# The last head group's token halves in reverse order, with a new interleaving of the attention and 64-key mask products

## The diff under test

Group 7 takes its half 1 before its half 0. Everything that counted halves by `2 * g + half` now looks up the place of the half in the new order (`PLACE`). The maxima of (7, 1) get a third buffer. The string of the order is a new one with the same number of each letter. The mask product pair changes from widths 128 and 64 to widths 64 and 64: the second product's last row now masks the queries 0 to 62 for the upper 64 keys, for which the two tables are loaded by 11 small DMAs instead of 4. The row DMAs of the last but one half are issued ahead of the loads of the first 4-bit weights.

```diff
+        HALVES = [(g, half) for g in range(NG - 1) for half in range(2)] + [(NG - 1, 1), (NG - 1, 0)]
+        PLACE = {at: n for n, at in enumerate(HALVES)}
+        STEPS = [(g, half, j) for g, half in HALVES for j in range(4 * half + 4)]
...
-                     "svksskdsvsksvvskksssvksskvsksskvssksvtksskssskkssvskskdssvkvkntvkkvkkdxvvkvkkvkkvkvkkkyzvkkkvvvv"
+                     "vskssvvsskksvsksskssksvsskkssvsksnkvtkksssddkvksdskvksvxvkskvskvkskvsksksvktkykkvkkvkkvdvkkzvvvv"
                      "do")
...
             for b in range(2):
                 rows = slice(64 * b, 64 * b + 64)
-                sp.dma_start(mask_sb[rows], mask.rearrange("(s k) n -> k s n", s=2)).then_inc(ld_tab, 16)
-                sp.dma_start(picks_sb[rows], ident.rearrange("(s k) n -> k s n", s=2)).then_inc(ld_tab, 16)
+                for dst, src in ((mask_sb, mask), (picks_sb, ident)):
+                    sp.dma_start(dst[rows, 0, :], src[0:SUB, :]).then_inc(ld_tab, 16)
+                    sp.dma_start(dst[64 * b:64 * b + SUB - 1, 1, :], src[SUB:P - 1, :]).then_inc(ld_tab, 16)
+            last_rows = slice(SUB - 1, P, SUB)
+            for dst, src in ((mask_sb[last_rows, 1, :], mask[0:1, :].broadcast_to([2, P])),
+                             (picks_sb[last_rows, 1, 0:SUB], ident.rearrange("(o a) b -> o (a b)", o=1)[:, 0:SUB * (P + 1):P + 1].broadcast_to([2, SUB])),
+                             (picks_sb[last_rows, 1, SUB:], ident[0:1, SUB:].broadcast_to([2, SUB]))):
+                sp.dma_start(dst, src, allow_slow_non_contiguous=True).then_inc(ld_tab, 16)
...
-            for g in range(NG):
-                for half in range(2):
-                    if g == NG - 1 and half == 1:
-                        sp.dma_start(shift_sb[:], shifts).then_inc(ld_shift, 16)
-                        sp.wait_ge(v_ringed, NG)
-                        load_tile(0, 0)
-                        load_words(1, 1)
-                    if g or half:
-                        put_rows(g, half)
-            sp.wait_ge(pv_step, STEP_AT[NG - 1, 0, 0])
+            for n, (g, half) in enumerate(HALVES):
+                if n:
+                    put_rows(g, half)
+                if n == len(HALVES) - 2:
+                    sp.dma_start(shift_sb[:], shifts).then_inc(ld_shift, 16)
+                    sp.wait_ge(v_ringed, NG)
+                    load_tile(0, 0)
+                    load_words(1, 1)
+            sp.wait_ge(pv_step, STEP_AT[NG - 1, 1, 0])
...
                     if diag:
-                        for s, cols in ((0, P), (1, SUB)):
-                            last = nc.tensor.matmul(dst[:, w - cols:w], picks_b[rows, s, :], mask_b[rows, s, P - cols:P], start=False, stop=(s == 1))
+                        for s in range(2):
+                            own = slice(w - P + SUB * s, w - SUB + SUB * s)
+                            last = nc.tensor.matmul(dst[:, own], picks_b[rows, s, :], mask_b[rows, s, SUB * s:SUB * s + SUB], start=False, stop=(s == 1))
...
-                if at[0] == 3 and g == NG - 1:
+                if (g, half, at[0]) == (NG - 1, 1, 4):
                     pool.wait_ge(w1_full, 1)
                     nc.gpsimd.tensor_tensor(w_full[:], w_full[:], w_scales[0][:], ALU.mult).then_inc(w1_scaled, 1)
```

More of the change, by code:

```diff
@@ L155, in build @@
         m_b = view(199.25, 4 * GH, f16).rearrange("p (i a) -> p i a", i=4)
-        m_neg = [view(199.5 + h / 8, 4 * GH, f16).rearrange("p (i a) -> p i a", i=4) for h in range(2)]
+        m_neg = [view(199.5 + h / 16, 4 * GH, f16).rearrange("p (i a) -> p i a", i=4) for h in range(3)]
         r_den = [view(199.75 + u / 16, 4 * GH, f32).rearrange("p (i a) -> p i a", i=4) for u in range(2)]
@@ L172, in build @@
         skips = small("skips", [P, DC, SUB])
+        TABS = 13
         ld_tab, tables_made = sem("ld_tab"), sem("tables_made")
@@ L221, in build, with turned_maxima, maxima_slot @@
         BESIDE_VALUES = [BEHIND[at:at + 2] for at in range(0, len(BEHIND), 2)]
-        def maxima_slot(half, k):
+        def turned_maxima(g, half):
+            return m_neg[2 if (g, half) == (NG - 1, 1) else half]
+        def maxima_slot(g, half, k):
             i, key, _, heads = SEARCH[half][k]
-            dst = m_b[:, i - 4, :] if key else m_neg[i // 4][:, i % 4, :]
+            dst = m_b[:, i - 4, :] if key else turned_maxima(g, half)[:, i % 4, :]
             r, b = heads[0]
             return dst[:, b:GH:2] if len(heads) == 2 else dst[:, 2 * r + b:2 * r + b + 1]
-        STEPS = [(g, half, j) for g in range(NG) for half in range(2) for j in range(4 * half + 4)]
+        HALVES = [(g, half) for g in range(NG - 1) for half in range(2)] + [(NG - 1, 1), (NG - 1, 0)]
+        PLACE = {at: n for n, at in enumerate(HALVES)}
+        STEPS = [(g, half, j) for g, half in HALVES for j in range(4 * half + 4)]
         STEP_AT = {step: n for n, step in enumerate(STEPS)}
@@ L248, in build @@
         RING = 3
[L250 to L254, removed]
-                     "svksskdsvsksvvskksssvksskvsksskvssksvtksskssskkssvskskdssvkvkntvkkvkkdxvvkvkkvkkvkvkkkyzvkkkvvvv"
+        ATTENTION = ("kkntsssksskskskssssvskkssvsskvvsskskssvskssksvsksksvsksksskssvtkssksssvsskksssnvssksvvtkskssskss"
+                     "vsksksvsskssksvvksssvssksdkvskssvskskssvtkssksvsksskkssnssksvdsksksvvtsksskssvsskksvskssksvssvkk"
+                     "sssvskkssvtksdsksdvsksskvsskksssvskksnsssvdkssksvvtsksskssvsskksvsksvssvskkssvskskssvsskksvtskds"
+                     "svsksskvsskkssskvsskssksvnvsssvtskssksksvskkssvsvsskkssvskssksdvkskssvkssdsksvtkskssvskskssksvnk"
+                     "sssksskvvtssksksssvsksskvsskvvsssksksdvkssskvsskskdvssksvtksskssvssksksksvsnksvvtskkssvskssskkss"
+                     "vskssvvsskksvsksskssksvsskkssvsksnkvtkksssddkvksdskvksvxvkskvskvkskvsksksvktkykkvkkvkkvdvkkzvvvv"
                      "do")
@@ L261, in out_beside, with before @@
                 return None
-            return (g, 0) if half else (g - 1, 1)
+            return HALVES[PLACE[g, half] - 1]
+        def before(g, half):
+            return PLACE[g - 1, half] + 1
         OUTS = 2 * NG - 1
@@ L267, in attention_order @@
             groups = range(NG)
-            halves = [(g, half) for g in groups for half in range(2)]
             streams = {
-                "k": iter([("keys", g, half, j, u) for g, half in halves for j in range(4 * half + 4) for u in exp_units(half, j)]),
-                "v": iter([("values", g, half, j) for g, half in halves for j in range(4 * half + 4)]),
-                "s": iter([("search", g, half, k) for g, half in halves for k in range(len(SEARCH[half]))
+                "k": iter([("keys", g, half, j, u) for g, half in HALVES for j in range(4 * half + 4) for u in exp_units(half, j)]),
+                "v": iter([("values", g, half, j) for g, half in HALVES for j in range(4 * half + 4)]),
+                "s": iter([("search", g, half, k) for g, half in HALVES for k in range(len(SEARCH[half]))
                            if g or (half, k) not in EARLY_UNITS]),
                 "n": iter([("negate", g, 1) for g in groups]),
-                "t": iter([("turn", g, half) for g, half in halves if g or half]),
-                "d": iter([("divide", n // 2, n % 2) for n in range(OUTS)]),
-                "o": iter([("out", NG - 1, 1)]),
+                "t": iter([("turn", g, half) for g, half in HALVES if g or half]),
+                "d": iter([("divide", g, half) for g, half in HALVES[:-1]]),
+                "o": iter([("out", *HALVES[-1])]),
                 "x": iter([("weights", 0, 0)]), "y": iter([("weights", 1, 0)]), "z": iter([("weights", 2, 0)])}
@@ L788, in turn_maxima @@
                 for i in range(4):
-                    last = nc.tensor.transpose(dst[0:GH, i * P:(i + 1) * P], m_neg[half][:, i, :], ident_h[:])
+                    last = nc.tensor.transpose(dst[0:GH, i * P:(i + 1) * P], turned_maxima(g, half)[:, i, :], ident_h[:])
                 last.then_inc(ring_full, 1)
@@ L825, in keys @@
                         g0, half0 = out_beside(*EXP_STEP[e - 2])
-                        pe.wait_ge(o_copied, 2 * g0 + half0 + 1)
+                        pe.wait_ge(o_copied, PLACE[g0, half0] + 1)
                 lo, hi = query_cols(half, j)
@@ L834, in keys @@
                     g0, half0 = out_beside(g, half, j)
-                    pe.wait_ge(o_kept, 2 * g0 + half0 + 1)
+                    pe.wait_ge(o_kept, PLACE[g0, half0] + 1)
                     for b in range(4):
@@ L847, in values @@
                     if n:
-                        pe.wait_ge(o_kept, 2 * g + half)
+                        pe.wait_ge(o_kept, PLACE[g, half])
                 pe.wait_ge(exp_done, EXP_TO[n])
@@ L858, in turn_out @@
             def turn_out(g, half, n):
-                pe.wait_ge(o_kept, 2 * g + half + 1)
+                pe.wait_ge(o_kept, PLACE[g, half] + 1)
                 bank = ring_slot(n)
@@ L1181, in _ @@
             norm_stage(1)
-            act.wait_ge(ld_tab, 6 * 16)
```

(25 more changed lines are left out.)

## The computation

```
def _L1_attn_ref(x, wq, wk, wv, wo):
    q, k, v = (proj(wq), proj(wk), proj(wv))        # 32 heads of 16
    q = _apply_rope(q, sin, cos)
    k = _apply_rope(k, sin, cos)
    scores = jnp.einsum('bnth,bnsh->bnts', q, k) * (1.0 / math.sqrt(h))
    scores = jnp.where(causal, scores, -jnp.inf)
    attn = jax.nn.softmax(scores, axis=-1)
    out = jnp.einsum('bnts,bnsh->bnth', attn, v)
    return jnp.einsum('btc,dc->btd', out, wo)
```

## The kernel as it stood

| | |
|---|---|
| time, median of 3 runs | 837.18 us (836.85 to 837.58) |
| profiled execution, its own time | 835.33 us |
| span of the profiled execution | 833.6 us |
| TensorE busy | 780.0 us (94%) |
| VectorE busy | 615.1 us (74%) |
| ScalarE busy | 441.4 us (53%) |
| GpSimd busy | 308.0 us (37%) |
| row maxima on VectorE (line 1717), 320 | 183.3 us |
| exponentials on ScalarE (line 1228), 160 | 143.6 us |
| mask products on TensorE (line 779), 512 | 49.8 us |

### Its profile

The page is one execution under the profiler, slowest core; times in us unless marked ns, Lnnn a source line. Parts: engine busy times, 40 slices in busy tenths (PEclk is TensorE's granted clock), DMA queues, the critical chain, the costliest instruction groups (busy, mean ns, idle before and its releaser), DMA issues.

```text
span 833.6 us, 19024 instructions
## 1 busy us (share of the span) xinstructions
PE 780.0 (94%) x7944; PEld 367.4 (44%) x7944; DVE 615.1 (74%) x875; ACT 441.4 (53%) x597; POOL 308.0 (37%) x235
## 2 busy tenths in 40 slices
PE   8659999887999999999999999999989999999997
PEld 2434444435444444444344444444425544444444
DVE  3999999997565434457769999999966887774344
ACT  4987777636654321143237788778885533332100
POOL 0799999991003000068311223322252122221000
PEclk9699999999999999999999999999999999999999
DMA  6900000005340000059700000000141033310011
GB/s 217 389 5 2 4 3 3 4 4 177 101 120 1 1 1 0 1 79 192 134 2 2 2 2 2 2 2 2 46 141 63 1 123 123 123 61 0 13 38 51
DMA packets 53296, 46.62 MB, mean 56 GB/s; under 512 B 38289, under 2 KB 44241, under 8 KB 53218
## 3 DMA queue, kind: packets, MB, share of 16 engines
q1 hardware_dynamic: 53218, 45.49, 18.8%
HBM read 34.87 MB, written 2.16 MB: 44 GB/s over the span
## 4 chain that ended last, share of the span: by engine, by line
PE 70%; DVE 15%; ACT 6%; issue 4%; POOL 3%; DMA 1%; SPq 1%; DVEq 0%; ACTq 0%; POOLq 0%
PE ps L932 13%; PE ps L696 10%; PE ps L673 9%; DVE arena L1501 8%; PE ps L854 8%; PE ps L968 7%; PE ps L752 6%; PE ps L775 6%; PE ps L831 4%; DVE arena L1717 2%; PE ps L517 2%; PE ps L779 2%; PE ps L583 2%; POOL arena L1329 1%; ACT arena L1228 1%
## 5 line engine op out<-in xcount | busy, mean ns | idle before, releaser
L1717 DVE TENSOR_REDUCE arena<-ps 128x1 f16<-128x512 f32 (+3 forms) x320 | 183.3, 630 | 15.0 <-PE ps L779 6.7
L1228 ACT ACTIVATE arena<-ps 128x1024 f32<-128x1024 f32 (+2 forms) x160 | 143.6, 941 | 36.5 <-PE ps L831 33.6
L1329 POOL TENSOR_TENSOR arena<-arena 128x1024 f32<-128x1024 f32 x62 | 145.4, 2390 | 8.0 <-DVE arena L1501 6.4
L1501 DVE TENSOR_TENSOR_SCAN arena<-arena,ps 128x1024 f32<-128x1024 f32 x64 | 142.1, 2269 | 2.0 <-PE ps L583 0.8
L932 PE MATMUL ps<-arena 128*128 128x512 f16 x528 | 114.6, 379 | 0.1
L696 PE MATMUL ps<-arena 128*128 128x512 f16 (+1 forms) x464 | 97.6, 372 | 1.0 <-ACT arena L1148 1.0
L775 PE MATMUL ps<-arena 64*128 64x512 f16 (+3 forms) x384 | 91.5, 328 | 3.2 <-DVE arena L1717 1.3
L1387 POOL TENSOR_SCALAR_AFFINE_SELECT arena<-arena 128x512 f32<-128x512 f32 x64 | 42.3, 669 | 122.8 <-ACT arena L1228 122.7
L673 PE MATMUL ps<-arena 128*128 128x512 f16 x384 | 87.5, 380 | 0.0
L583 PEld LDWEIGHTS ps<-arena 64*128 64x128 f16 x3072 | 50.6, 97 | 71.7 <-DVE arena L1501 62.5
L1069 ACT ACTIVATE arena<-arena,negA 128x1024 f32<-128x1024 f32 x64 | 72.1, 1144 | 18.8 <-DVE arena L1501 17.8
(11 more groups left out here) (186 smaller groups left out, 967.4 us busy)
## 6 DMA issues: line engine op xcount, KB each, us to landing
arena<-in_w_q_dram SPq DMA_DIRECT2D x11, 768.0 KB, 4.2
arena<-c_rows SPq DMA_DIRECT2D x16, 512.0 KB, 10.7
arena<-in_w_s_dram SPq DMA_DIRECT2D x11, 384.0 KB, 4.9
arena<-in_x_fm_dram SPq DMA_DIRECT2D x8, 256.0 KB, 4.2
out_dram<-arena SPq DMA_DIRECT2D x8, 256.0 KB, 2.0
arena<-in_wg_dram SPq DMA_DIRECT2D x1, 1792.0 KB, 10.0
arena<-in_wu_dram SPq DMA_DIRECT2D x1, 1792.0 KB, 7.4
arena<-in_wd_dram SPq DMA_DIRECT2D x1, 1792.0 KB, 11.3
```

Of the source, the lines that this page charges most:

```text
L1228: nc.scalar.activation(dst, src, ACT.Exp, scale=float(HD) ** -0.5).then_inc(exp_done, 1)
L1329: nc.gpsimd.tensor_tensor(hC[i % 4][:], hst[i % 3][:], c_all[:, n, :], ALU.mult).then_inc(hc_done, 1)
L1501: nc.vector.tensor_tensor_scan(hst[i % 3][:], dA[i % 3][:], banks(2 * (i % 2), 2), 0.0, ALU.mult, ALU.add).then_inc(scan_done, 1)
L1717: nc.vector.reduce_max(maxima_slot(half, k), ps[:, ring_bank(n), 0:len(heads) * w].rearrange("p (a w) -> p a w", a=len(heads)), AX, negate ...
```

## Expected

VectorE's maxima were taken to bound the attention up to about 605 us, ScalarE's exponentials after. Last division at 622.1 for 627.74 us gains 5.6 us, less 0.6 for corner cuts; forecast 832.0 us, between 829.0 and 835.3.

## On the chip

New time over old: 0.9978, so close to no change.

The changed kernel takes 835.22 us (median of 11 runs, 833.0 to 836.85), the kernel before 836.85 us in the same comparison. The ratio is 0.9978, with a 95% interval of 0.9967 to 0.9988: faster by 1.6 us, a third of the 5.2 us that the prediction named, and just inside the slow end of its range.

The account below looks back on a forecast made before the run.

Parts of the forecast that it names:

- The end of the attention: Behind the last row maximum: 10 exponential steps, not 18, paced by ScalarE; last division at 622.1 us instead of 627.74.
- Who paces the stretch before: Up to about 605 us VectorE's row maxima set the pace, busy 18.64 of 20 us; TensorE, 19.66 of 20, does not.
- The 3.9 us of unpacking: First weight tile's unpacking, put ahead of the last maxima, adds 3.9 us on VectorE; they end near 607.5 us.
- The narrow masks: 64-key mask products cut 216 ns groups to about 189 ns, some 5 us of TensorE; only 1.5 us gained.
- The rows' transfer: No weights beside the row transfer now, where TensorE idled 0.96 us; four second-half steps, about 3.8 us, cover it.
- The 0.6 us for corner cuts: Taken off the 5.6 us gain for corner cuts that queue behind the 3.11 us scaling on GpSimd.
- Behind the attention: The stage after the attention is bound by TensorE, so it keeps the gain.

## Looking back

### Why the prediction had the length of the end right and the stretch ahead of it wrong

The main cause of the measured outcome: the reversed halves and the new order win 8.1 us behind the last row maximum and lose as much ahead of it (8.3 us with the wide mask products), where TensorE sets the pace and gets the moved steps as added work. The gain left is that of the 64-key mask products, 1.9 us, and a fall of TensorE's clock behind the attention takes 0.9 to 1.1 us of it. With the new order and the old, wide mask products the kernel took 838.09 us, 1.0009 of before (0.9999 to 1.002). With the narrow mask products alone in the old order it took 835.38 us, 0.9983 of before (0.997 to 0.9996), while the whole change measures 0.9978, and 0.9991 (0.998 to 1.0002) when it was run once more.

The prediction's own terms add up to a gain of 5.0 us, which is 832.2 us from 837.18 us; the 832.0 us that it named is 0.2 us below its sum.

- **The end of the attention: the length was right, its path only in part.** The forecast was that 10 exponential steps instead of 18 behind the last maximum bring the last division 14.6 us behind it (607.5 to 622.1), not 22.6 us. Measured are 14.5 us, in two traces of the changed kernel. The last exponential ends 9.5 us behind the last maximum (forecast 9.7 us), and the last division 5.0 us later (forecast 4.9 us). The prediction had ScalarE's exponentials pace this stretch. In the changed kernel the chain that ended last runs through them only up to 619.84 us, and then for 5.5 us through GpSimd's corner cuts and one scaling of finished values (619.89 to 625.42 us). In the kernel before, GpSimd's part of the chain was 3.1 us of corner cuts. Some of the agreement is therefore luck. No run took work from GpSimd, so what it costs there is not shown.

- **Who paces the stretch before: the step that failed.** The prediction took VectorE as the only bound up to the last maximum, from its 18.64 of 20 us and from the weight loads' 38.3 us of idle time behind the maxima, and set TensorE's 19.66 of 20 us aside. But the idle time of the weight loads is not that of the products: TensorE was busy for 175.2 of the 177.7 us up to the last maximum. The waits in the kernel before, around the maxima, in us in total, times, longest, show it the other way round:

```profile
DVE arena L1717 <- PE ps L779: 2.9, 11, 0.6
DVE arena L1717 <- PE ps L775: 2.8, 11, 0.4
...
PE ps L775 <- DVE arena L1717: 0.7, 3, 0.2
```

VectorE's maxima (line 1717) waited 5.7 us for TensorE's scores and masks (775 and 779), and TensorE's products waited 0.7 us for the maxima. The prediction therefore put the last maximum at VectorE's added work, +3.9 us, less 1.5 us, +2.4 us in all. Measured is +6.2 us. The eight exponential steps and six value steps that no longer lie behind the last maximum lie ahead of it, and there their products are on TensorE's path: a value step takes 0.8 to 1.0 us and an exponential step 0.2 to 0.3 us in the chain, an estimate of 6.4 to 8.4 us together. With the first weights sent early, so that no wait for a transfer is left, the last maximum is still 6.1 us later than with the narrow masks alone in the old order (181.9 and 175.8 us behind the start of the last value projection), and TensorE is busy for 5.7 us more of that time (178.2 and 172.4 us). So the 6.17 us are 6.09 us for the new order and 1.94 us for the wait for that transfer, less the 1.86 us that the narrow masks save.

- **The 3.9 us of unpacking: not on the path.** This was the term that the prediction charged in place of TensorE's. With the weights early, cutting the first unpacking away moved the last maximum by nothing (181.9 us in both); VectorE was busy for 3.4 us less, and its waits for TensorE's mask products grew by 3.4 us. The unpacking fills time in which VectorE waits anyway.

- **The scales: a wait that the prediction missed.** VectorE now reaches the unpacking 174.3 us behind the start of the last value projection (604.04 - 429.79), not 181.7 us (609.14 - 427.46), but its weights are sent at the same place of the sequence as before, behind the rows of the last but one half. VectorE, and behind it all, stood 2.4 us for the scales, which landed 5.85 us after their issue. Sent one half earlier, they cost nothing: the last maximum came 1.9 us earlier, the last division 1.5 us, and the ratio to before fell to 0.9945 (0.9928 to 0.9963) and 0.9953 in a repetition. The next scales of the same 384 KB, issued at 615.62 us with only the last rows beside them, landed after 3.5 us; the late ones were issued amid four other weight transfers. The Trainium skill, "DMA: Bandwidth & Descriptors", section "Anatomy of one DMA — SWDGE (gpsimd) path", puts a transfer that GpSimd issues at about 2.0 us plus its bytes at 436 GB/s, which would be an estimate of 2.9 us for 384 KB. The scales are issued by SyncE and took 3.5 us nearly alone and 5.85 us in company; the measurement decides.

- **The narrow masks: the size was off, and the reason.** The prediction gave them 1.5 us, as idle time of VectorE that shrinks. In the old order they save 1.9 us up to the last maximum, in the new order 2.1 us (186.0 to 183.8 or 183.9). The cut in the products is 216 to 189 ns for half of them, as forecast; TensorE's busy time up to the last maximum falls by 2.7 us in the old order, not by the forecast's some 5 us, and most of that becomes time saved, as it does where TensorE sets the pace. The weight load ahead of each product keeps its 128 columns. The Trainium skill, "TensorE: Matmul & The Clock Gate", section "LDWEIGHTS (loading the stationary operand)", says that a weight load costs by its columns and not by its rows. The trace agrees as far as the load stays as it was, 94 ns before and 95 ns after; but loads of only 4 columns take 84 ns in the same trace of before, so its durations hardly go by columns, and the measurement decides.

- **The rows' transfer: misread.** The prediction held that weights no longer stand beside it, and counted on its wait being covered. The edit that was to issue the last but one half's rows ahead of the first weights changed nothing: in both kernels those weights are issued behind these rows (599.8 us before, 599.5 us after) and well ahead of the last rows, and one more transfer of scales is issued 1.1 us behind the start of the last rows' issue (607.52 and 615.62 us). The last transfer takes 2.2 to 2.3 us, not 1.8, and TensorE's weight loads wait 1.14 us for it (1.02 us in the second trace), against 0.96 us before.

- **The 0.6 us for corner cuts behind the 3.1 us scaling of weights on GpSimd: not told apart.** The whole end took 14.5 us, which is the forecast without the 0.6 us; but GpSimd is on the path, as said above. With the weights early and the first unpacking cut away the chain lies on GpSimd for all of 11.8 us (610.86 to 622.68), and the end takes 14.9 us.

- **Behind the attention: 0.9 to 1.1 us lost to the clock.** The prediction let the next stage keep the gain. In both traces of the changed kernel and in that of the narrow masks alone, TensorE's granted clock is 0.50 to 0.58 over 2 us or more just behind the last division, that is at or near the lower level of 1.2 GHz, and the stretch from the last division to the output projection, mostly transposes, takes 5.5 to 5.7 us instead of 4.6. The stage was bound by TensorE as forecast, and the fall took half of the 1.9 us that reached it.

### What to carry to other kernels

Moving steps out of a tail into a stretch in which another engine looks like the bound is free only if TensorE has real gaps there. Here two engines that were both busy over 93% in fixed, interleaved orders looked like one bound and one follower, and the idle time of TensorE's weight loads "behind" VectorE did not show slack of TensorE. The waits of the products themselves did: 0.7 us against VectorE's 5.7 us. When an engine's work is moved earlier in the order, the transfer that feeds it has to be moved too: here that was one number, and it was worth more than the rest of the change. The traces account for 3.4 us with it and for 0.8 to 1.0 us without.

### What the runs showed of the hardware that was not expected

The mean granted clock of a whole run goes with the fall behind the attention: it is 0.978 to 0.980 in the three traces that have the fall and 0.982 to 0.986 in the five that don't. The changed kernel's 12 runs of the second comparison all had 0.978 to 0.980 (of its first 11, nine had 0.978 to 0.981 and two 0.984), and 11 of 12 with the narrow masks alone had 0.980 or less. With the new order and wide masks all 11 had 0.981 to 0.984, with the weights early 15 of 20 had 0.982 to 0.988, and the kernel before had 0.981 or more in 27 of 31. So whether the clock falls there seems to go with the kernel's timing and is not chance alone. Before the fall TensorE was busy for 9.86 of 14 us (612 to 626 us, changed kernel), and in the kernel with early weights for 8.11 of 10 us from 610 to 620 us; but before had 6.95 of 10 us from 620 to 630 us without a fall. What decides it was not tried and stays open. The ratios of the kernels with early weights are 0.0004 to 0.0014 lower than their traces account for, within their intervals.
